# The root of the first attention stream's statistics: from GpSimd's queue to VectorE

**Trace summary.** One profiled execution on the slowest core, in us unless ns is written; L12 is line 12 of the kernel. 1 busy time (PEld: TensorE's weight loads), 2 busy tenths in 40 slices (PEclk: granted clock), 3 DMA queues, 4 the chain that ended last, 5 costly groups with the idle time before them and its releaser, 6 DMA issues.

```text
span 1183.9 us, 18816 instructions
## 1 busy us (share of the span) xinstructions
PE 1016.2 (86%) x6667; PEld 676.7 (57%) x6669; DVE 698.9 (59%) x1430; ACT 525.0 (44%) x883; POOL 338.3 (29%) x647
## 2 busy tenths in 40 slices
PE   7499999999999687888988899974637978999998
PEld 4478888888887333333456558662314434657566
DVE  5864445445446378677565442685795755773753
ACT  3332222222243577665545541434663643554643
POOL 5133443433431646434343200333223100000000
PEclk9599999999999779988999989976677988999999
DMA  6301121121350000000000200020000000000000
GB/s 146 65 23 45 40 50 43 41 52 40 115 174 1 1 2 3 2 2 3 2 3 3 104 23 1 1 54 1 2 2 2 3 2 0 1 10 1 9 10 9
DMA packets 63068, 32.26 MB, mean 27 GB/s; under 512 B 47697, under 2 KB 61665, under 8 KB 62737
## 3 DMA queue, kind: packets, MB, share of 16 engines
q1 hardware_dynamic: 62992, 31.27, 10.0%
HBM read 29.81 MB, written 1.05 MB: 26 GB/s over the span
## 4 chain that ended last, share of the span: by engine, by line
PE 68%; DVE 16%; issue 4%; ACT 4%; POOL 3%; DMA 0%; POOLq 0%; DVEq 0%; ACTq 0%
PE bank L803 17%; PE bank L829 8%; PE bank L938 4%; PE bank L1227 3%; PE bank L1421 3%; PE bank L1156 3%; PE bank L1053 3%; PE bank L1021 2%; PE bank L983 2%; PE bank L1207 2%; DVE mx L2428 2%; PE bank L1260 1%; DVE mxc L2428 1%; PE bank L1037 1%; PE bank L1243 1%
## 5 line engine op out<-in xcount | busy, mean ns | idle before, releaser
L2428 DVE TENSOR_REDUCE mx<-bank 128x2 f32<-128x512 f32 (+1 forms) x176 | 117.9, 689 | 73.7 <-PE bank L1156 37.6
L1831 ACT ACTIVATE prob<-bank 128x512 f32<-128x512 f32 x176 | 103.0, 597 | 82.3 <-PE bank L1207 55.1
L1599 ACT ACTIVATE hhi<-hh 128x512 fp32r<-128x512 f32 x72 | 45.6, 634 | 156.4 <-DVE hh L2266 144.0
L2262 DVE TENSOR_TENSOR hu<-bank,sg 128x512 f32<-128x512 f32 x64 | 44.3, 692 | 92.7 <-PE bank L803 92.7
L803 PE MATMUL bank<-xh,wh 128*128 128x512 f32 x288 | 91.3, 398 | 0.3 <-DVE hh L2266 0.3
L803 PE MATMUL bank<-xlo,wh 128*128 128x512 f32 x288 | 90.8, 397 | 0.0
L803 PE MATMUL bank<-xh,wl 128*128 128x512 f32 x288 | 90.7, 396 | 0.0
L2254 DVE TENSOR_TENSOR hlo<-hh,hhi 128x512 fp32r<-128x512 f32 x72 | 57.1, 794 | 50.4 <-ACT hhi L1599 50.4
L2873 POOL TENSOR_TENSOR wl<-wraw,wh 128x512 fp32r<-128x512 f32 x72 | 81.2, 1128 | 13.0 <-POOL wh L2870 13.0
L2841 POOL TENSOR_TENSOR rs<-ve,power 128x4 f32<-128x4 f32 x16 | 19.6, 1228 | 213.6 <-DVE ve L2308 74.5
L1677 ACT ACTIVATE sg<-bank 128x512 f32<-128x512 f32 x72 | 43.2, 600 | 64.2 <-PE bank L803 64.2
(11 more groups left out here) (456 smaller groups left out, 2260.6 us busy)
## 6 DMA issues: line engine op xcount, KB each, us to landing
wraw<-in_L_ffn_wg_dram SPq DMA_DIRECT2D x64, 64.0 KB, 2.3
wraw<-in_L_ffn_wu_dram SPq DMA_DIRECT2D x64, 64.0 KB, 2.4
wraw<-in_L_ffn_wd_dram SPq DMA_DIRECT2D x32, 128.0 KB, 2.4
l_raw<-in_L_ffn_w_dram SPq DMA_DIRECT2D x2, 1024.0 KB, 7.2
mun<-in_L_ffn_mu_dram SPq DMA_DIRECT2D x1, 2048.0 KB, 7.7
xs<-in_x_dram SPq DMA_DIRECT2D x2, 512.0 KB, 4.4
w1s<-in_L_ffn_W_dram SPq DMA_DIRECT2D x2, 512.0 KB, 8.1
stage<-in_L_ffn_W_in_base_dram SPq DMA_DIRECT2D x1, 1024.0 KB, 8.2
```

What stands on the lines that cost most here:

```text
L1599: return act.activation(dst, src, ACT.Copy, scale=scale)
L1831: act.activation(t.prob[k][:, :], bank[3 + n % 2][:, :], ACT.Exp).then_inc(S("probs"), 1)
L2262: tt(hu[k % 2][:, :], bank[4 + (n + 1) % 4][:, :], sg[k % 2][:, :], ALU.mult).then_inc(once("up_used"), 1)
L2428: V.reduce_max(out_, bank[n % 3][:, :].rearrange("p (h t) -> p h t", h=heads), AX, negate=True)\
```

**Starting point.**

- time, median of 3 runs: 1189.42 us (1187.84 to 1190.53)
- profiled execution: own time: 1185.68 us
- profiled execution: span: 1183.9 us
- PE busy: 1016.2 us (86%)
- DVE busy: 698.9 us (59%)
- ACT busy: 525.0 us (44%)
- POOL busy: 338.3 us (29%)
- mean granted TensorE clock: 0.915 of full speed
- chain that ended last, by engine: PE 68%, DVE 16%, issue 4%, ACT 4%, POOL 3%

**Reference program.**

```python
def _layernorm(x, axis=-1, eps=1e-05):
    m = jnp.mean(x, axis=axis, keepdims=True)
    v = jnp.var(x, axis=axis, keepdims=True)
    return (x - m) / jnp.sqrt(v + eps)
...
x = x + jnp.tanh(g_ffn[0]) * _L0_ffn_ref(_layernorm(x, axis=-1), ...)      # 64 experts and 2 shared ones
x = x + jnp.tanh(g_xattn[1]) * _L1_xattn_ref(_layernorm(x, axis=-1), ctx_512, ctx_512)   # 32 query, 8 key heads
x = x + jnp.tanh(g_ffn[1]) * _L1_ffn_ref(_layernorm(x, axis=-1), ...)      # causal attention, 16 heads, and an MLP
...                                                                         # layers 2 and 3
```

**Change tried.** When statistics of more than 4 tiles are asked (only the call in front of stream A has 8), VectorE takes the root itself: the variance becomes an awaited step, and `rsqrt` follows with nine small instructions on a 128x8 tile, each awaited: two for the seed, three and four for the two refinements. The matching `root` goes out of GpSimd's list, so that its clearing and its first key split stand directly behind the clearing of the semaphores. The other roots, those of two calls with 4 tiles among them, stay with GpSimd.

```diff
@@ stats_of, VectorE @@
-                ask(ts(vex[:, t], mvx[:, t, 1], scale ** -2, 1e-5 * scale ** -2, ALU.mult, ALU.add))
-                root_made()
+                var = ts(vex[:, t], mvx[:, t, 1], scale ** -2, 1e-5 * scale ** -2, ALU.mult, ALU.add)
+                if len(tiles) > T0:
+                    step(var)
+                    rsqrt(step, rsx[:, t], vex[:, t])
+                else:
+                    ask(var)
+                    root_made()
                 step(stt(out=nmx[:, t], in0=mvx[:, t, 0], scalar=-1.0, in1=rsx[:, t], op0=ALU.mult, op1=ALU.mult))
@@ GpSimd, behind the experts @@
             end_loop(3, [n for n in STAGES[2] if n])
             step = Steps(pool, S("pool_step_b"))
-            root(rsx[:, :], vex[:, :])
             step(G.memset(qst[:, :, :], 0.0))
             step(G.memset(kstx[:, :, :, :], 1.0))
```

**Outcome.** New time over old: 0.992, so faster.

The changed kernel takes 1177.47 us (median of 7 runs, 1176.30 to 1184.23) against 1189.42 us (median of 7, 1185.34 to 1190.53): a ratio of 0.992, 95% interval 0.9896 to 0.9945, or some 9.5 us. The two profiled spans differ by 9.4 us (1183.9 and 1174.5). So it is faster, by the ratio about as much as was forecast.

What follows compares the result with a forecast made beforehand. At the start of attention stream A the kernel was taken as bound by GpSimd, idling for the variance ahead of work not needing it. 1189.4 - 7.6 (queue) - 1 (clock) = 1181 us, range 1175 to 1185.

Steps and rivals of the forecast that it cites:

- the queue's gain: Start of attention stream A: clearing and key split run inside GpSimd's idling, so TensorE turns the first queries 7.6 us earlier.
- the price of the root on VectorE: Before stream A: nine awaited steps, 2.9 to 3.0 us against about 1.85 via GpSimd; `xn` slips 0.2 us at most.
- The clock's share: Behind TensorE's pause before the first queries: the clock's fall to 0.50 may be shorter, counted as 1 us of gain.
- The danger that was named: A half-speed stretch in a later TensorE-bound stage, worth up to 10 us, giving 1192 us; chance of slower 0.06.

**Why the prediction was right.**

The forecast was 1181 us, with a range of 1175 to 1185; the measured median is 1177.47 us, and by the ratio the gain is 9.5 us (6.5 to 12.4) where 8.6 were forecast.

**The main cause is the order of GpSimd's list.** The prediction said that GpSimd's clearing and first key split, some 10 us of work, waited for a variance that they do not use, and would fit into 23 us of idling once the root was gone from ahead of them. That is what the runs show. In the changed kernel the clearing and the split were over at 381.28 us, 12.53 us before GpSimd had its next data, though they took 13.9 us beside the experts' tail and not the 10.4 us that were forecast. With the order alone changed, and the root still on GpSimd, the kernel took 1176.41 us beside 1174.59 us of the whole change and 1189.56 us of the kernel before on the same chip, and the first query split came 28.68 us after the experts' last weight split, as in the whole change (28.67 and 28.68), against 36.59 us before. With the root moved to VectorE but GpSimd's wait left in place, the first query split gained only 1.74 us, and the time was 0.9972 of before (0.9946 to 0.9998).

**The size of the queue's gain was right: 7.6 us forecast, 7.9 us measured** at TensorE's first turn of the queries, counted from the last weight split (39.07 us before, 31.14 after). Most of the 0.3 us between them is the price of the root on VectorE, for which the forecast let the normalised tokens `xn` slip by 0.2 us. It was put at 2.9 to 3.0 us, nine steps of 0.17 us and a wait of 0.15 each; the steps in fact follow every 0.20 us, so that variance to scale takes 2.03 us (389.33 to 391.36) against 2.02 through GpSimd (388.97 to 390.99). The wait of 0.15 us was read behind the step that hands over to the next part of VectorE's list, and does not stand between the steps of the root. So `xn` did not slip at all: it starts 27.54 us after the last split, 27.56 before. In both kernels it is behind ScalarE's own copies, which run until `xn` starts, and not behind the scale, which was there about 1.1 us earlier.

**The clock's share was counted as 1 us. Up to the first value product (attention probabilities times values) it is about 1.6 us in the profiles of the two kernels, but the shorter pause does not always bring it, and at the end it is not resolved.** Between TensorE's first turn of the queries and the first value product the changed kernel takes 21.9 us against 23.5 before. A kernel with the old order and the old, late first turn, whose pause of TensorE was filled with 34 matmuls of no use, takes 22.0 us there. The times go with the granted clock: over the 24 us behind the first turn (within 1 us) its mean was 0.50 before, 0.57 after and 0.58 with the pause filled. With the order alone changed, TensorE waited just as briefly for the queries as in the whole change (1.04 and 1.05 us), and yet one of its two profiles has 0.50 and 23.4 us there, as before, and the other 0.58 and 21.9. The clock can thus fall for as long behind a short pause as behind a long one: that most of the pause is gone does not explain a shorter fall, as the forecast hoped it might, and that the 1 us came out near is in part luck. The filled kernel's time was 0.998 of before (0.9952 to 1.0009). Behind the first value product the profiles scatter: of the same two profiles with the order alone changed, one needs 757.8 us from there to the end (812.4 less 54.6) and the other 752.9 (805.9 less 53.0). One or two us cannot be followed through that.

**The danger that was named, a half-speed stretch of the clock moving into a later stage and costing up to 10 us, did not come.** The mean clock rose from 0.915 to 0.922, and from the first value product to the end the changed kernel takes 756.4 us (809.4 less 53.0) against 756.6 before.

**What the prediction left out cost nothing that the rows show.** The clearing now runs beside the tail of the experts, where VectorE rounds weights: one such step on 2048 columns lasts 2.60 us where it took 1.28. TensorE's wait for the experts' last hidden rows is 1.01 us in both, and the start of `xn` did not move, so that slack was there.

How large the gain is at the end is known less well than the 7.9 us. On the first chip the medians differ by 11.95 us, while the ratio of the runs gives 9.5 us and the two profiled spans 9.4. On a second chip the same two kernels took 1174.59 and 1189.56 us, a ratio of 0.9881 (0.9842 to 0.992), or 14.2 us (9.5 to 18.8), more than the 7 to 11 us expected there. The 8.6 us forecast lie inside the first interval and below the second. What makes the gain larger on the second chip stays open.

**What to carry to other kernels.**

Read the list of an engine with low use in order, and ask of each wait what stands behind it that does not need it. GpSimd was busy 29% of the span here, and 8 us of its work were on the path to the end only because an instruction with a late operand stood ahead of them. Moving the wait is enough; moving its work to another engine is a second, separate question, and here, once the wait had moved, it brought nothing that could be told apart. When timing such a change, count landmarks from an event just ahead of it, so that what wanders earlier stays out.

**What the runs showed of the hardware that was not expected.**

A VectorE step of 8 columns can take as long as a GpSimd memset beside it. In the kernel with the root on VectorE and GpSimd's clearing still behind the wait for the variance, both start together: the first two int32 steps of the root, `tensor_scalar` on 128x8, lasted 1.85 and 1.83 us beside bfloat16 memsets of 1.80 us each; in the changed kernel, with GpSimd idle, the same steps lasted 0.17 us. The two-input steps behind them, beside float32 memsets, kept their 0.17 us.

The Trainium skill, on the page "SBUF — State Buffer", section "SBUF: two separate sides", says that VectorE and GpSimd share one pair of ports as an exclusive lock: the one that starts first holds it for its whole instruction, and the other blocks until then; VectorE needs it in a two-port mode, or with two inputs from SBUF against a GpSimd instruction that reads. The trace agrees, by the 1.85 us beside 1.80 for the one-input steps and the 0.17 us for the two-input ones beside memsets, which read nothing. No row shows the mode of a step, nor which of the two took the ports first: the records of the first step and its memset start 0.03 us apart (388.62 and 388.65), those of the second pair together. So the order matters twice: before, the root and the clearing stood one behind the other on GpSimd; with the root on VectorE and the old place of the clearing, the clearing holds up the root.

Filling the pause did not keep the clock up for long. Through the filled pause it was 1.00 with TensorE busy 9.50 of 12 us, but over the next 24 us its mean was 0.58 with TensorE busy 19.69 of them. Nor did the clock need a long pause to fall: with the order alone changed, TensorE waited 1.04 us for the queries, and in one profile the clock was 0.50 for the 24 us behind that, with TensorE busy 20.10 of them.
